# A three-block transformer stack on one core: casts moved to ScalarE, q and k spread piece by piece, loads behind the first spreading, and another order of products in the last batch

## The chip, the core and the metric

The kernel runs on one core of one Trainium2 chip. The metric is the device time of one execution in microseconds (us). The core has five engines that work side by side: TensorE (PE, matrix products), VectorE (DVE), ScalarE (ACT), GpSimd (POOL) and SyncE (SP, which here only issues transfers). Each engine takes its instructions in the order in which the program lists them. An instruction starts when it has come to the head of its engine's list and the semaphores that it waits for have come.

## What is computed

Four batches of 256 rows by 512 columns go through four layers, each added to its input after a normalisation of the rows: attention A, an expert layer, attention B, and the same expert layer again. Cut to what matters:

```python
x = x + attn_a(layernorm(x))   # qkv product, clip, row norm of q and k, 32 heads of 16, causal softmax with a slope per head, product with Wout
x = x + ffn(layernorm(x))      # x @ W_base.T + bias, plus 2 of 8 experts of rank 16, chosen by a softmax over 8 logits
x = x + attn_b(layernorm(x))   # like attn_a: 32 heads of 16, causal, biases on q, k, v and output, no norm, no slope
x = x + ffn(layernorm(x))
```

Both attentions run over the 256 positions of a batch.

## The kernel before

The work is cut into eight stages g: stages 0 to 3 are the four batches through attention A and the expert layer, stages 4 to 7 the four batches through attention B and the expert layer. A stage has two tiles t of 128 rows. The operands of the large products are split into a high and a low part, so that a chunk of 128 of the 512 inner columns is three passes on PE (lines 638 to 640). The first stage's qkv product is not split (line 661).

The heads are 16 wide. q and k are split into three bf16 pieces each (high, middle, low: `piece_high` on ACT, `piece_rest` on DVE, `piece_mid` and `piece_low` on POOL), and transfers then spread these pieces over the partitions of `qt` and `kt` so that one product of a head has all six pairs of pieces: `expand` (lines 600 to 608) for one half n of the heads, q or k, waits for the low piece and issues six transfers of 128 KB. In stage 0 k's are issued from ACT's queue (`expand_k`, lines 832 to 838), everything else from SP. A half has landed when all its twelve transfers have.

Per head there is `s` (lines 702 and 703, PE), whose row maxima `s_max` takes (line 1154, DVE); then `peak_pieces` (POOL), `peak_turn` (PE), `peak_copy` and the transfer `peak_rows` (ACT). Per pair of heads there is `st` (lines 721 and 723, PE), `exp` (line 934, ACT), `mask` (line 1055, POOL), and per two pairs `pv` (line 747, PE), `o_copy`, `o_turn`, `o_norm`. After the heads come `at` (line 763) with its split into high and low, the product `wo` with `wo_out` (line 1186), the second norm (`ln2_stats`, `ln2_power`, `ln2_norm`), `x2t` and its split, the product `h` (lines 791 and 792) with the logits and the experts' first factors, the routing (`h_out` to `route_weight`, lines 1201 to 1249), `hwt` with its split, and the product `ffn` with five chunks, of which the last needs the routing. `ffn_out` (line 1259) adds it to x2 and `y_store` stores it. The product's results lie in two banks of `ps_mm` that the units of work take in turn: a unit waits until the unit two before it has been read (`wait_mm_free`).

x2 is the residual: `x2_load` brings it, from stage 4 on `x2_bias` (line 1069, POOL) adds a row, `x2_plus` (line 1063) adds another after the norm.

The order of the work on every engine comes from a planner in the kernel itself. `work()` lists the steps with their engine, an assumed length and what they come after; `order_of_work()` gives each a rank, adds to it a number per kind of step from a table (SHIFT: a first number, and one that is multiplied by the stage), and then lets every engine take the ready step of lowest rank. The engines' programs are the plan in that order, so the table decides what stands between what, in all stages. SP's list begins with fixed transfers: x, the constants, the twelve chunks of the first qkv weight, the constant rows of `qt` and `kt`, and three broadcast rows (`load_rows`, line 577). The later weight chunks (`w_load`, 12 to 40) pass through six slots, each cast on ACT (`w_high`, line 847) and subtracted on DVE or POOL (`w_low`, `w_low_pool`).

Of the kernel before, what the change touches and what calls it, by code (L numbers as in the profile page):

```python
# [61 lines left out]
SHIFT = dict(at=(-171.6, -0.79), at_high=(-60.1, 1.29), at_low=(-8.3, 0), exp=(-145.4, -1.05), expand=(170, -1.28),
             expand_k=(-189.2, -0.91), ffn=(13.2, -0.15), ffn_out=(173.5, 0), h=(16.5, 0.57), h_out=(-72.3, -2.06),
             hwt=(-102.1, -0.22), hwt_high=(54.8, -0.64), hwt_low=(338.5, 0.32), land_expand=(-4.4, 0),
             land_expand_k=(16.9, 0), land_w_load=(12.3, 0), land_x2_load=(-3.2, 0), land_x_load=(-6.6, -0.18),
             land_y_store=(6.6, -0.17), lift=(-99.4, 1.42), ln1_norm=(332.5, -0.25), ln1_power=(190.3, -0.95),
             ln1_stats=(387.1, 0), ln2_norm=(-72.1, -0.56), ln2_power=(23.3, 0), ln2_stats=(-161.4, 0.58),
             mask=(-66.1, -1.45), o_copy=(-80.7, -0.34), o_norm=(1.1, 0.46), o_turn=(-48, -0.27),
             peak_copy=(610.6, -0.56), peak_pieces=(-63.6, -0.09), peak_rows=(21.5, 1.09),
             peak_turn=(-167.3, -0.78), piece_high=(-215.9, -0.11), piece_low=(-88.9, 0.35),  # L70
             piece_mid=(203, -0.61), piece_rest=(-194.6, 0.06), pv=(12.3, 0), qk_norm=(369.2, 0),
             qk_power=(-2.2, 0.15), qkv=(11.2, -0.9), qkv_out=(-13.7, 0), route_exp=(-368.2, 2.25),
             route_max=(-23, -2.08), route_rank=(-449.7, 0), route_weight=(-481.1, 1.61), s=(-2.7, 0.43),
             s_max=(-327.1, -0.45), small_constants=(-185, 0), st=(-16.3, 0.83), turn=(-95.9, 0.73),
             w_high=(-320.9, 0), w_load=(68.8, -0.07), w_low=(50.4, -2.4), w_low_pool=(58.7, -0.9),
             wo=(-34.2, 1.48), wo_out=(49.1, 0.7), x2_bias=(-30.7, 0), x2_load=(45.2, 0.32), x2_plus=(-84.9, 0.14),
             x2t=(-47.9, -0.71), x2t_high=(248.5, -1.65), x2t_low=(-232.6, -0.79), x_load=(45.7, 0.81),
             xt=(-79, 0.43), xt_high=(-49.3, -0.18), xt_low=(-52.6, -1.81), y_store=(-94.2, 0.64))
# [7 lines left out]
def work():  # L86
# [6 lines left out]
    def spread(g, n, u):  # L93
        return ("expand", g, n, u) if g or not u else ("expand_k", g, n)
# [9 lines left out]
    for n in range(3 * KC, N_B + KC):  # L104
        add("w_load", (n,), "SP", 0.46, ([("x_load", 1)] if n == 3 * KC else []) +
            [lows(n - STAGED)] +
            ([("qkv", 0, 1, (n - STAGED) // KC, KC - 1)] if n < 3 * KC + STAGED else []), landing=4.0)
    for n in range(N_B + KC):
# [3 lines left out]
        if n >= N_B:  # L112
# [3 lines left out]
            0.69 if on_vector(n) else 1.27, [("w_high", n)])  # L116
    add("constants_in", (0,), "queue", 2.3, [("piece_in", 3 * KC - 1)])
    add("small_constants", (0,), "DVE", 0.5, [("constants_in", 0)])
    for g in range(STAGES):
# [4 lines left out]
            [("xt", b, 1), ("y_store", g - NB, 1)] + ([("piece_in", 3 * KC - 1)] if g == 1 else []), landing=4.0)  # L124
# [126 lines left out]
def order_of_work(shift=SHIFT, load=LOAD):  # L251
# [1123 lines left out]
```

## Time and profile before

| | |
|---|---|
| median of 3 runs | 525.54 us (525.36 to 529.44) |
| the profiled execution | 526.57 us |
| its span, first to last instruction | 524.7 us |
| PE busy | 474.2 us, 90% |
| DVE busy | 362.3 us, 69% |
| ACT busy | 265.3 us, 51% |
| POOL busy | 270.7 us, 52% |
| DMA | 50.58 MB, mean 96 GB/s |

All times of rows are us from the start of the span. A matmul's end is modelled, so a busy PE also covers short waits between dependent products. The granted clock is given as a share of full speed: 1.00 is 2.4 GHz and 0.50 is 1.2 GHz. In brackets stands how long the engine had been idle and who released it.

### The profile page before, as it was taken

How to read it: one execution, taken by the hardware profiler on the slowest of the kernel's cores; microseconds unless marked ns; L12 is line 12 of the kernel's file. 1: busy time of each engine (PE TensorE's matmuls, PEld its weight loads, DVE VectorE, ACT ScalarE, POOL GpSimd, SP SyncE). 2: the span in 40 equal slices, each digit the busy share in tenths (PEclk: the TensorE clock that was granted, in tenths of full speed). 3: DMA queues.
4: the chain of work that ended last, by engine and by line, in shares of the span. 5: the costliest groups of instructions: out<-in, count | busy, mean ns of one | idle time of the engine just before them, and what ended most of it. 6: DMA issues, size and time to landing. Idle time of an engine off the chain costs nothing.

```text
span 524.7 us, 11407 instructions
## 1 busy us (share of the span) xinstructions
PE 474.2 (90%) x3784; PEld 347.5 (66%) x3784; DVE 362.3 (69%) x1553; ACT 265.3 (51%) x490; POOL 270.7 (52%) x513
## 2 busy tenths in 40 slices
PE   3992599889999999979999989999999999999766
PEld 1451277557766776768677877788778877676455
DVE  3662677678849998876965896859576866685233
ACT  5574086737752787635534546436444643164320
POOL 4688168727641785337434375358334643463330
PEclk9997599999999999999999999999999999999778
DMA  8929821540057006470325113430433041400101
GB/s 271 171 90 262 195 81 34 151 123 3 3 142 213 11 23 205 144 196 1 96 75 166 41 50 96 132 93 11 134 98 87 25 118 57 128 3 23 62 0 41
DMA packets 42850, 50.58 MB, mean 96 GB/s; under 512 B 6140, under 2 KB 31484, under 8 KB 42748
## 3 DMA queue, kind: packets, MB, share of 16 engines
q1 hardware_dynamic: 39432, 47.89, 32.8%
q10 hardware_dynamic: 3360, 1.97, 1.7%
q8 instruction: 31, 0.51, 0.4%
q14 instruction: 27, 0.22, 0.1%
HBM read 20.08 MB, written 4.19 MB: 46 GB/s over the span
## 4 chain that ended last, share of the span: by engine, by line
PE 61%; DVE 15%; DMA 8%; POOL 6%; ACT 5%; issue 4%; ACTq 1%; POOLq 0%; DVEq 0%
PE ps_mm L638 11%; PE ps_mm L639 10%; PE ps_mm L640 10%; PE ps_pv L747 8%; DVE masked L1154 5%; PE ps_st L721 4%; PE ps_s L703 3%; DMA xa<-x 3%; PE ps_tr L645 3%; PE ps_s L702 3%; DMA qt<-nmt 2%; DMA kt<-pieces_t 2%; PE ps_pv L645 2%; PE ps_st L723 2%; PE ps_mm L791 2%
## 5 line engine op out<-in xcount | busy, mean ns | idle before, releaser
L1154 DVE CUSTOM_DVE_ANT_0 masked<-ps_s,cbf 128x128 f32<-128x128 f32 (+1 forms) x512 | 153.0, 352 | 36.4 <-PE ps_s L703 35.4
L934 ACT ACTIVATE pt<-ps_st 128x768 f32<-128x768 f32 x128 | 103.5, 809 | 65.7 <-PE ps_st L723 48.0
L1055 POOL TENSOR_SCALAR_AFFINE_SELECT pt<-pt 128x512 f32<-128x512 f32 x128 | 82.7, 647 | 104.5 <-ACT pt L934 104.2
L702 PE MATMUL ps_s<-kt,qt 109*128 109x128 bf16 x256 | 54.4, 227 | 15.2 <-DMA kt<-pieces_t 12.5
L703 PE MATMUL ps_s<-kt,qt 109*128 109x256 bf16 x256 | 63.7, 280 | 0.0
L721 PE MATMUL ps_st<-qt,kt 112*128 112x256 bf16 x256 | 57.0, 276 | 5.6 <-DMA qt<-nmt 4.2
L747 PE MATMUL ps_pv<-pt,v 128*17 128x256 f32 (+1 forms) x1024 | 54.7, 331 | 4.7 <-DVE on L1171 2.6
L723 PE MATMUL ps_st<-qt,kt 112*128 112x128 bf16 x256 | 49.0, 218 | 0.0
L638 PE MATMUL ps_mm<-wq_h,xt_h 128*128 128x512 f32 x104 | 48.1, 462 | 0.2 <-issue 0.2
L702 PEld LDWEIGHTS ps_s<-kt,qt 109*128 109x128 bf16 x256 | 24.6, 98 | 35.6 <-issue 21.4
L943 ACT ACTIVATE ot<-ps_pv 128x256 f32<-128x256 f32 x64 | 24.4, 382 | 40.0 <-PE ps_pv L747 39.7
L747 PEld LDWEIGHTS ps_pv<-pt,v 128*17 128x17 f32 x1024 | 23.9, 97 | 29.3 <-issue 9.6
L1154 DVE DVE_READ_ACCUMULATOR2_ANT pm<- 128x1 f32 x512 | 42.4, 83 | 0.0
L639 PE MATMUL ps_mm<-wq_l,xt_h 128*128 128x512 f32 x104 | 41.5, 399 | 0.0
L640 PE MATMUL ps_mm<-wq_h,xt_l 128*128 128x512 f32 x104 | 41.4, 398 | 0.0
L721 PEld LDWEIGHTS ps_st<-qt,kt 112*128 112x128 bf16 x256 | 24.8, 97 | 24.6 <-issue 17.0
L638 PE MATMUL ps_mm<-xt_h,wq_h 128*128 128x256 f32 x128 | 40.0, 313 | 0.0
L1030 POOL TENSOR_TENSOR pieces_t<-rest,pieces_t 128x512 bf16<-128x512 f32 x32 | 37.2, 1164 | 2.7
L639 PE MATMUL ps_mm<-xt_l,wq_h 128*128 128x256 f32 x128 | 36.0, 281 | 0.0
L640 PE MATMUL ps_mm<-xt_h,wq_l 128*128 128x256 f32 x128 | 36.0, 281 | 0.0
L1026 POOL CAST pieces_t<-rest 128x512 bf16<-128x512 f32 x32 | 20.3, 635 | 18.2 <-DVE rest L1136 17.1
L638 PE MATMUL ps_mm<-wb_h,at_h 128*128 128x512 f32 x64 | 29.4, 460 | 0.0
(134 smaller groups left out, 1160.0 us busy)
## 6 DMA issues: line engine op xcount, KB each, us to landing
qt<-pieces_t SPq DMA_DIRECT2D x96, 128.0 KB
kt<-pieces_t SPq DMA_DIRECT2D x84, 128.0 KB
stage<-wqkv SPq DMA_DIRECT2D x18, 256.0 KB, 3.9
xa<-x SPq DMA_DIRECT2D x4, 512.0 KB, 7.2
stage<-wout SPq DMA_DIRECT2D x8, 256.0 KB, 4.2
x<-x SPq DMA_DIRECT2D x4, 512.0 KB, 4.3
mid<-x SPq DMA_DIRECT2D x8, 256.0 KB, 2.5
xa<-mid SPq DMA_DIRECT2D x4, 512.0 KB, 4.3
```

What stands on the lines that cost most here:

```text
L638: pe.matmul(dst, a_h(c), b_h(c), start=start, stop=False)
L639: pe.matmul(dst, a_h(c), b_l(c), start=False, stop=False)
L640: return pe.matmul(dst, a_l(c), b_h(c), start=False, stop=stop)
L702: pe.matmul(bank[:, 0:P], qt[0:PEAK, h, 0:P], kt[0:PEAK, h, 0:P], start=True, stop=True)
L703: pe.matmul(bank[:, P:3 * P], qt[0:PEAK, h, P:2 * P], kt[0:PEAK, h, :], start=True, stop=True)\
L721: pe.matmul(bank[:, 0:3 * P].rearrange("p (b q) -> p b q", b=3)[:, 0:3:2, :], kt[0:ROWS, h, 0:P], qt[0:ROWS, h, :].rearrange("p (b q) -> p ...
L723: ins = pe.matmul(bank[:, P:2 * P], kt[0:ROWS, h, P:2 * P], qt[0:ROWS, h, P:2 * P], start=True, stop=True)
L747: ins = pe.matmul(ps_pv[32 * j:32 * j + HD + 1, cols], v[:, g % 2, part, h, :], rhs, start=part == 0, stop=part == 1, skip_group_check=Tru ...
L934: nc.scalar.activation(pt[:, p % PT_RING, :, :], ps_st[:, :].rearrange("p (e f) -> p e f", e=2)[:, :, 0:SEQ + P], ACT.Exp, scale=HD ** -0. ...
L1030: nc.gpsimd.tensor_tensor(part(pieces_t[:, u, 2, :, :], g, t), rest_of(g, u), part(pieces_t[:, u, 1, :, :], g, t), ALU.subtract)\
L1055: nc.gpsimd.affine_select(out=w, in_=w, compare_op=ALU.is_ge, fill=0.0, base=0, pattern=[[0, 4], [1, P]], channel_multiplier=-1).then_inc( ...
L1154: ins = nc.vector.tensor_tensor_reduce(masked[:, h % 2, part], bank[:, part], cbf[:, 3 * P - keys:3 * P], 1.0, -3.0e38, ALU.add, ALU.max, ...
```

## The change

- `piece_mid` moves from POOL to ACT, in all stages (32 instructions).
- `expand` becomes two steps: `spread_high` issues the three transfers of the high piece when that is there, `spread_low` the three of the middle and low pieces, each behind its own wait. `expand_k` likewise becomes `spread_high_k` and `spread_low_k` on ACT's queue.
- The three broadcast rows leave the fixed list and become a step (`row_load`) that comes after the first stage's q has been issued; `x_load` of stage 2, `x2_load` of stage 0 and the weights from chunk 12 on are also placed behind that.
- In the last stage the residual is kept in `xa` instead of `x2`, so its load waits for the transposes of `xa` and no longer for the stores of the stage before. In the plan `wo` of the last stage does not wait for it, `ffn` of tile 0 does not wait for `h` of tile 1, and neither waits for `x2_plus`.
- SHIFT has a new number for nearly every kind, with two more for the first and the last stage; the `moves` that stand for the transfers are served in the order in which they came.

```diff
-    def spread(g, n, u):
-        return ("expand", g, n, u) if g or not u else ("expand_k", g, n)
...
-                add("piece_mid", (g, t, u), "POOL", 0.7, [("piece_rest", g, t, u)])
+                add("piece_mid", (g, t, u), "ACT", 0.56, [("piece_rest", g, t, u)])
...
+                add("spread_high" + kind, own, queue, 1.95, [("piece_high", g, 1 if a else n, u),
+                                                             ("st", b, PAIRS * (n + 1) - 1)])
+                add("spread_low" + kind, own, queue, 1.95, [("piece_low", g, 1 if a else n, u), ("spread_high" + kind, *own)])
...
-        add("x2_load", (g,), "SP", 0.5, [("y_store", b, 1)] if g else [("turn", 0, 1, 1)], landing=4.0)
+        add("x2_load", (g,), "SP", 0.5, [("xt", g, 1)] if g == STAGES - 1 else [("y_store", b, 1)] if g else [("turn", 0, 1, 1), ("spread_low", 0, 1, 0)], landing=4.0)
...
-                first = [("x2t_low", g, t), ("x2_plus", g, t), lows(N_LOW - 1), ("h", g, 1)]
+                first = [("x2t_low", g, t), lows(N_LOW - 1)] + ([] if ends else [("x2_plus", g, t)]) + ([] if ends and t == 0 else [("h", g, 1)])
...
-SHIFT = dict(at=(-171.6, -0.79), at_high=(-60.1, 1.29), at_low=(-8.3, 0), exp=(-145.4, -1.05), expand=(170, -1.28),
+SHIFT = dict(at=(-2.4, 0.62, -18.2, 1.6), at_high=(-143.3, 0.3, -0.7), at_low=(150.8, 0.27, -4.1, 8.2),
...
+            def spread(g, n, u, low):
+
+                t = NT - 1 if g < NB else n
                 if g:
                     sp.wait_ge(S["st_done"], NP * (g - 1) + PAIRS * (n + 1))
-                heads = slice(WIDE * GH * n, WIDE * GH * (n + 1))
                 for r, piece in enumerate((PIECES_Q, PIECES_K)[u]):
-                    sp.dma_start((qt, kt)[u][r:FENCE:SLOTS, heads, :], pieces_t[:, u, piece, WIDE * n:WIDE * (n + 1), :])\
+                    if (piece > 0) == low:
+                        sp.wait_ge(S[("piece_high", "piece_mid", "piece_low")[piece]], turn_no(g, t, u))
+                        sp.dma_start((qt, kt)[u][r:FENCE:SLOTS, half(n), :],
+                                     pieces_t[:, u, piece, WIDE * n:WIDE * (n + 1), :]).then_inc(S[f"qk_in{n}"], 16)
```

The order in which SP issues its first transfers, before, from the end of the fixed list on (`row<-rows` are the broadcast rows, `stage<-wout` and the like the later weights, `qt<-pieces_t` q's spreading):

```order
L622 DMA kt<-const2 16x8192
L577 DMA row<-rows 128x512 x3
L584 DMA xa<-x 128x2x512
L573 DMA stage<-wout 128x512 x3
L592 DMA x2<-x 128x2x512
L573 DMA stage<-wout 128x512
L573 DMA stage<-wbase 128x512 x4
L607 DMA qt<-pieces_t 16x8x512 x6
L584 DMA xa<-x 128x2x512
L607 DMA qt<-pieces_t 16x8x512 x6
```

And with the change (`qt<-pieces_t x12` is all of stage 0's q; k's are on ACT's list in both):

```order
L675 DMA kt<-const2 16x8192
L628 DMA xa<-x 128x2x512
L654 DMA qt<-pieces_t 16x8x512 x12
L628 DMA xa<-x 128x2x512
L621 DMA row<-rows 128x512 x3
L638 DMA x2<-x 128x2x512
L616 DMA stage<-wout 128x512 x4
L616 DMA stage<-wbase 128x512 x4
L616 DMA stage<-wgate 128x136 x4
L628 DMA xa<-x 128x2x512
```

The broadcast rows, the residual and the weight chunks from 12 on now stand behind the whole of q, where six of the weights and the residual stood ahead of it.

PE around the first heads, before (`ps_s` lines are heads, `ps_mm` lines a chunk of stage 1's qkv; the piece begins at head 9 of stage 0):

```order
L702 MATMUL ps_s<-kt,qt 128x128
L703 MATMUL ps_s<-kt,qt 128x256
L702 MATMUL ps_s<-kt,qt 128x128
L703 MATMUL ps_s<-kt,qt 128x256
L709 MATMUL ps_tr<-cbf,nms 128x128
L702 MATMUL ps_s<-kt,qt 128x128
L703 MATMUL ps_s<-kt,qt 128x256
L645 MATMUL ps_tr<-ident_r,qf 128x128 x4
L638 MATMUL ps_mm<-wq_h,xt_h 128x512
L639 MATMUL ps_mm<-wq_l,xt_h 128x512
L640 MATMUL ps_mm<-wq_h,xt_l 128x512
```

With the change, from head 3 of stage 0 on (lines 753 and 754 are the heads, 689 to 691 a chunk):

```order
L753 MATMUL ps_s<-kt,qt 128x128
L754 MATMUL ps_s<-kt,qt 128x256
L689 MATMUL ps_mm<-wq_h,xt_h 128x512
L690 MATMUL ps_mm<-wq_l,xt_h 128x512
L691 MATMUL ps_mm<-wq_h,xt_l 128x512
L753 MATMUL ps_s<-kt,qt 128x128
L754 MATMUL ps_s<-kt,qt 128x256
L689 MATMUL ps_mm<-wq_h,xt_h 128x512
L690 MATMUL ps_mm<-wq_l,xt_h 128x512
L691 MATMUL ps_mm<-wq_h,xt_l 128x512
```

Where before eleven heads stood in a row ahead of the first chunk, now a chunk or a transpose stands between any two of them.

PE in the last batch, before, from the transpose of tile 1 to the first chunk of `ffn` of tile 0 and from its fourth chunk on (`ps_tr<-ident_r,on` is `x2t`, `wg` is `h`, `wb` a chunk of `ffn`, `hs` is `hwt`, `wl` the chunk that needs the routing):

```order
L645 MATMUL ps_tr<-ident_r,on 128x128 x4
L791 MATMUL ps_mm<-wg,at_h 128x272
L792 MATMUL ps_mm<-wg,at_l 128x136
...
L792 MATMUL ps_mm<-wg,at_l 128x136
L638 MATMUL ps_mm<-wb_h,at_h 128x512
L639 MATMUL ps_mm<-wb_l,at_h 128x512
L640 MATMUL ps_mm<-wb_h,at_l 128x512
...
L640 MATMUL ps_mm<-wb_h,at_l 128x512
L645 MATMUL ps_tr<-ident_r,hs 128x128 x2
L638 MATMUL ps_mm<-wl_h,hw_h 128x512
L639 MATMUL ps_mm<-wl_l,hw_h 128x512
```

With the change, from the last of `h` of tile 0 to `hwt` and the chunk behind it:

```order
L843 MATMUL ps_mm<-wg,at_l 128x136
L689 MATMUL ps_mm<-wb_h,at_h 128x512
L690 MATMUL ps_mm<-wb_l,at_h 128x512
L691 MATMUL ps_mm<-wb_h,at_l 128x512
L696 MATMUL ps_tr<-ident_r,on 128x128 x4
L689 MATMUL ps_mm<-wb_h,at_h 128x512
...
L691 MATMUL ps_mm<-wb_h,at_l 128x512
L842 MATMUL ps_mm<-wg,at_h 128x272
...
L843 MATMUL ps_mm<-wg,at_l 128x136
L696 MATMUL ps_tr<-ident_r,hs 128x128 x2
L689 MATMUL ps_mm<-wl_h,hw_h 128x512
```

The first four chunks of `ffn` of tile 0 stand now ahead of `h` of tile 1 and no longer between it and `hwt`.

## Rows read from the trace of the kernel before

**Rows 1.** Busy time by stretch and granted clock (69.40, 114.50: first exp of stages 0, 1).

```profile
core 0: us, PE busy (x) PEld busy (x) DVE busy (x) ACT busy (x) POOL busy (x), PEclk, DMA share, GB/s
0.00:43.95 43.95, 33.04 (x104) 17.27 (x104) 23.55 (x42) 25.94 (x48) 30.07 (x50) 1.00 0.73 190
43.95:56.42 12.47, 0.00 (x1) 0.03 (x2) 1.57 (x3) 4.23 (x7) 7.85 (x9) 0.63 1.12 242
56.42:69.40 12.98, 11.50 (x52) 6.29 (x53) 10.70 (x61) 3.11 (x10) 4.69 (x13) 0.57 0.56 134
69.40:114.50 45.10, 40.96 (x369) 27.11 (x366) 35.54 (x174) 30.95 (x56) 28.89 (x60) 1.00 0.34 102
114.50:489.20 374.70, 363.61 (x3159) 278.01 (x3158) 279.53 (x1246) 195.90 (x360) 191.44 (x371) 1.00 0.30 85
489.20:503.00 13.80, 10.52 (x48) 7.21 (x48) 4.22 (x10) 2.58 (x4) 4.20 (x6) 0.75 0.12 38
503.00:514.70 11.70, 8.68 (x32) 7.36 (x33) 5.07 (x18) 2.25 (x5) 3.59 (x5) 0.57 0.00 0
514.70:524.70 10.00, 5.93 (x25) 4.26 (x24) 2.16 (x4) 0.38 (x1) 0.00 (x0) 1.00 0.15 54
```

**Rows 2.** Timeline of the opening: start, length, engine, line, operation, tiles, idle before.

```profile
10.25 1.56 SPq L577 DMA_DIRECT2D row<-rows  x3
...
27.23 0.69 DVE L1091 BATCH_NORM_STATS2 st<-xa 128x6 f32<-128x512 f32 x1 [2.11 <-DMA xa<-x]
...
37.42 0.63 ACT L897 ACTIVATE pieces_t<-rest 128x512 bf16<-128x512 f32 x1
...
39.13 4.76 SPq L607 DMA_DIRECT2D qt<-pieces_t  x6
...
42.11 4.03 ACTq L837 DMA_DIRECT2D kt<-pieces_t  x6
...
56.42 0.26 PE L702 MATMUL ps_s<-kt,qt 109*128 109x128 bf16 x1 [12.47 <-DMA kt<-pieces_t]
```

**Rows 3.** DMA queues from 46 to 56 us: q1 is SP's, q10 is ACT's; packets, MB, share.

```profile
q1 hardware_dynamic: 1252, 1.42, 64.5%
q10 hardware_dynamic: 1074, 0.98, 46.1%
```

**Rows 4.** Groups of instructions by line: busy us, mean ns, idle before and its releasers.

```profile
L1154 DVE CUSTOM_DVE_ANT_0 masked<-ps_s,cbf 128x128 f32<-128x128 f32 (+1 forms) x512 | 153.0, 352 | 36.4 <-PE ps_s L703 35.4
...
L1026 POOL CAST pieces_t<-rest 128x512 bf16<-128x512 f32 x32 | 20.3, 635 | 18.2 <-DVE rest L1136 17.1 <-DVE rest L1142 0.9
...
L897 ACT ACTIVATE pieces_t<-rest 128x512 bf16<-128x512 f32 x16 | 10.1, 631 | 0.4
```

**Rows 5.** Timeline of the last batch, from the last pairs of heads to the end.

```profile
490.77 1.43 PE L747 MATMUL ps_pv<-pt,v 128*17 128x256 f32 x16 [1.11 <-POOL pt L1055]
...
492.51 2.49 POOL L1069 TENSOR_TENSOR x<-x,row 128x512 f32<-128x512 f32 x2 [1.80 <-DMA x<-mid]
...
495.78 0.69 DVE L1178 TENSOR_TENSOR at_l<-ps_tr,at_h 128x512 fp32r<-128x512 f32 x1 [1.83 <-ACT at_h L949]
...
497.47 0.51 PE L638 MATMUL ps_mm<-wo_h,at_h 128*128 128x512 f32 x1
...
509.57 0.59 PE L791 MATMUL ps_mm<-wg,at_h 128*128 128x272 f32 x1 [1.47 <-DVE at_l L1101]
...
511.39 0.73 PE L638 MATMUL ps_mm<-wb_h,at_h 128*128 128x512 f32 x1
...
514.63 0.42 DVE L1249 TENSOR_TENSOR hs<-hs,pr 128x256 f32<-128x256 f32 x1
...
517.08 0.50 PE L638 MATMUL ps_mm<-wl_h,hw_h 128*128 128x512 f32 x1 [0.93 <-DVE hw_l L1253]
...
517.88 0.39 PE L638 MATMUL ps_mm<-wb_h,at_h 128*128 128x512 f32 x1
...
521.60 0.69 DVE L1259 TENSOR_TENSOR x<-ps_mm,x 128x512 f32<-128x512 f32 x1 [2.82 <-PE ps_mm L640]
```

More of the change, by code:

```diff
@@ L57 @@
 TAKEN_BY = {"wo_out": "wo", "ffn_out": "ffn", "h_out": "h", "qkv_out": "qkv", "piece_rest": "qkv"}
+SINGLE = ("route_max", "route_exp", "route_rank", "route_weight", "hwt", "hwt_high", "hwt_low", "x_load", "x2_load")
 PRODUCTS = ("qkv", "wo", "ffn", "h")
 LOAD = dict(PE=1.5, DVE=1.5)
-TRANSFER = dict(w_load=(0.8, 2.4), x_load=(1.5, 2.4), x2_load=(1.5, 2.4), y_store=(0.8, 1.8), expand=(2.6, 0.6),
-                expand_k=(2.6, 0.6))
-SHIFT = dict(at=(-171.6, -0.79), at_high=(-60.1, 1.29), at_low=(-8.3, 0), exp=(-145.4, -1.05), expand=(170, -1.28),
[L63 to L78, printed above, removed]
@@ L93, in spread @@
     def spread(g, n, u):
-        return ("expand", g, n, u) if g or not u else ("expand_k", g, n)
+        return ("spread_low", g, n, u) if g or not u else ("spread_low_k", g, n)
     def lows(n):
@@ L209, in work @@
             ends = g == STAGES - 1
-            first = [("at_low", g, 0 if ends else 1), ("x2_load", g)]
+            first, held = [("at_low", g, 0 if ends else 1)], [("x2_load", g)]
             if g % NB == 0:
@@ L214, in work @@
                 add("x2_bias", (g, t), "POOL", 1.28, [("x2_load", g)])
-                first.append(("x2_bias", g, t))
+                held.append(("x2_bias", g, t))
+            first += [("ffn", b, 1, KC)] if ends else held
             for c in range(KC):
@@ L218, in work @@
                     take="products" if c == 0 else None)
-            add("wo_out", (g, t), "DVE", 0.69, [("wo", g, t, KC - 1)], give="products")
+            add("wo_out", (g, t), "DVE", 0.69, [("wo", g, t, KC - 1)] + held, give="products")
             add("ln2_stats", (g, t), "DVE", 0.9, [("wo_out", g, t)])
@@ L308, in order_of_work @@
                         continue
-                    if best is None or rank[k] < best[0]:
-                        best = (rank[k], k)
+                    place = came.get(k, 0.0) if engine == "moves" else rank[k]
+                    if best is None or place < best[0]:
+                        best = (place, k)
                 if best:
@@ L346, in order_of_work @@
                         needs[u] -= 1
+                        came[u] = now
     return order, now
@@ L474, in turn_no, with sums, x2_landed, part @@
             return 2 * NT * g + 2 * t + u + 1
+        def sums(g):
+            return xa if g == STAGES - 1 else x2
+        def x2_landed(g):
+            return (S["x2_last"], 16) if g == STAGES - 1 else (S["x2_in"], 16 * (g + 1))
         def normed(g, t, u):
             return x2[:, u, :] if g == 0 and t else qf[:, u, :]
+        def part(of, g, t):
+            if g < NB:
+                return of[:, :, t * P:(t + 1) * P]
+            return of[:, 2 * t:2 * t + 2, :]
+        def rest_of(g, u):
+            return rest[:, u, :].rearrange("p (c q) -> p c q", q=P if g < NB else SEQ)
+        def half(n):
+            return slice(WIDE * GH * n, WIDE * GH * (n + 1))
         def qk_landed(g):
@@ L574, in w_load, with row_load @@
                     .then_inc(piece_in[n] if n < N_QKV_A else stage_in[slot_of(n)], 16)
-            def load_rows(n):
-                sp.dma_start(row[:, n, :], rows[n:n + 1, :].partition_broadcast(P)).then_inc(S["row_in"], 16)
+            def row_load(_):
+                for n in range(3):
+                    sp.dma_start(row[:, n, :], rows[n:n + 1, :].partition_broadcast(P)).then_inc(S["row_in"], 16)
             def x_load(g):
@@ L623, in _ @@
                     .then_inc(S["extra_in"], 16)
-            for n in range(3):
-                load_rows(n)
-            does = {"x_load": x_load, "x2_load": x2_load, "y_store": y_store, "expand": expand,
+            does = {"row_load": row_load, "x_load": x_load, "x2_load": x2_load, "y_store": y_store, "spread_high": spread_high, "spread_low": spread_low,
                     "w_load": w_load}
@@ L910, in piece_high, with piece_mid @@
                 ins.then_inc(S["piece_high"], 1)
+            def piece_mid(g, t, u):
+                act.wait_ge(S["piece_rest"], turn_no(g, t, u))
+                nc.scalar.activation(part(pieces_t[:, u, 1, :, :], g, t), rest_of(g, u), ACT.Copy).then_inc(S["piece_mid"], 1)
             def peak_copy(g, n):
```

114 lines of the change are left out of this document (72 added, 42 removed).

## The prediction

> **What bounds the kernel now.** I read the table of stretches first [rows 1]. From 114.50 us to 489.20 us PE is busy for 363.61 of 374.70 us at the full clock: the middle is PE's, and no other engine is busy there for more than 279.53 us (DVE). What PE loses lies at the two ends. Until 43.95 it is idle for 10.9 us, then from 43.95 to 56.42 it does nothing at all, and up to 69.40 it works at a clock of 0.57. From 489.20 on there are 35.5 us in which the last batch has nothing beside it, and the clock is at 0.75 and 0.57 for the first 25.5 of them. Next come the two ends in the timeline. In the opening [rows 2] PE's first head waits 12.47 us, and the releaser is the transfer that spreads k. That transfer was issued from 42.11 to 46.14, so it took 10.3 us after its last issue. SP's q transfers began only at 39.13, behind weights and residual. DVE stood 2.11 us at 27.23 for x of stage 1, which SP had issued behind three broadcast rows (10.25). In the last batch [rows 5] the chain goes from the last `pv` (490.77) over `wo` (from its third chunk on at 497.47), `h` of tile 1 (509.57 to 511.39), the routing (last DVE product from 514.63 to 515.05), the routed chunk (517.08) and five chunks of tile 1 (517.88 to 521.60) to the last `ffn_out`.
>
> **The opening: 11 us less.** The heads of stage 0 start when all twelve transfers of half 0 have landed. k is later than q, because k of tile 1 is the last thing that is turned. ACT makes its high piece at 37.42 and is done at 38.05 [rows 2]. With the change DVE's stall of 2.11 us should go, since the broadcast rows are no longer ahead of x, but two casts of 0.63 us each (the like cast on ACT [rows 4]) are now ahead on ACT, so I leave that moment at 37.5. Then come six transfers of high pieces at 4.03 / 6 = 0.67 us each, with one cast between them (42.1), a cast and a norm (43.5), and the three low transfers of half 0 (45.5). That is hardly earlier than the last issue before, 46.14. What changes is the company. Before, SP's own list moved 1.42 MB and ACT's 0.98 MB in the ten us from 46 on [rows 3], so k went at 98 GB/s, and half 0 alone is 0.79 MB. With the change half of k goes out while only q is under way. Nine transfers, 1.18 MB, must land for half 0 (the high pieces of half 1 are issued ahead of its low ones). I let a third land by 41, before x of stage 2, rows and residual start, and the other 0.79 MB at 98 GB/s: 8 us, so the heads start at 48.5 to 49. I take 48.5, that is 7.9 us earlier. Bounds: if k had the 243 GB/s of both queues, it would land some 2 us (my allowance) after its last issue, 47.5 (8.9 us earlier); if it again took 10.3 us after the last issue, 55.8 (0.6 earlier).
>
> The two queues moved 1252 and 1074 packets in the same ten us [rows 3]: nearly alike, though SP's had been issued first. The Trainium skill (DMA: Bandwidth & Descriptors, section Queues, rings and completion order) says that each DMA engine takes turns between the queues packet by packet. By that rule, with which the rows agree, k on ACT's queue still shares with rows, residual and weights from 41 on, so moving these back on SP's list helps q fully and k only in part; without it, in order of issue, k would be done by about 46.
>
> The second part of the opening is what PE does between the heads. Counted in the two orders, three chunks of stage 1's qkv stand ahead of the first `st` before, fourteen with the change. A head costs DVE two instructions of 0.352 us [rows 4], 0.70 us, and PE waits for it. Sixteen heads are 11.3 us of DVE, and with the six evictions and remainders that stand between them I make it 17, so the first `exp` comes at 65.5 instead of 69.40. A chunk is 3.72 / 5 = 0.74 us of PE at the full clock (517.88 to 521.60 [rows 5]), so eleven chunks, 8.1 us, are then gone from the first attention, which took 45.10 us with PE busy for 40.96 [rows 1]. It can't go below the others' work: DVE has 35.54 us there, ACT 30.95, POOL 28.89. Eight later weight chunks come to it (ACT casts, POOL subtracts), four middle casts leave POOL. I take 38 us. The first `exp` of stage 1, up to which both kernels have done the same products, then comes at 103.5 instead of 114.50: **11 us less**, with bounds of 4 (k late and the first attention not shortened below 42) and 15.
>
> **The cast of the middle piece: 0.** 32 instructions of 0.635 us leave POOL, 20.3 us in all, and 32 of about 0.63 us come to ACT [rows 4]. ACT is busy for 265 us, so that it goes to 285 of some 518. POOL had waited 17.1 us for DVE's remainder ahead of these casts; ACT now has this wait in its list, with `exp` queued behind it and PE behind `exp`. I cost it at nothing, because ACT was busy only half of the middle (195.90 of 374.70 us [rows 1]) and the plan puts heads' work between remainder and cast; the price without that cover is in the rivals.
>
> **The middle: 0.5 us more.** The order is another in every stage, but the products are the same. In the two orders PE changes between split products and the rest 429 times before and 461 times now. A chunk's first pass after such a change or a wait shows 0.50 or 0.51 us where one in a row shows 0.39 [rows 5], so sixteen more entries at 0.11 are 1.8 us; finer mixing lets waits end earlier. I take 0.5, from 6 less (half of the 11.1 us in which PE is idle there) to 5 more.
>
> **The last batch: 2 us more.** Two chunks of `wo` of tile 0 move ahead of the last pairs of heads. Before, they covered the split of the last `at`, ready at 495.78 + 0.69 = 496.47, but at the low clock they lasted until 497.47: 1.0 us gained. They also fill the wait of 1.11 us ahead of the last `pv`, which at 1.43 us ran slow; 0.5 for that, so 1.5 us less (0 to 2.4). Keeping the residual in `xa` gains nothing itself: its bias was done at 492.51 + 2.49 = 495.0, and `wo_out` reads it after 499.
>
> Behind that the new order loses. `h` of tile 1 now stands behind four chunks of `ffn` instead of the wait of 1.47 us at 509.57 [rows 5]. At 0.74 us they fit about that wait and the slow clock's loss; at half the clock they are 5.9 us. I put `h` of tile 1 2 us later (0 to 3.7). The routing took 517.08 - 511.39 = 5.7 us before and had these chunks as cover; now PE is idle in it. And the banks: the units now follow one another as `h` 0, `ffn` 0, `h` 1, `ffn` 1, so tile 1's `ffn` takes the bank of tile 0's and waits for its `ffn_out`, 0.69 us, where before it followed directly. Not standing behind the fourth chunk wins `hwt` 0.7. With the last five chunks at the full clock that is even, at half the clock 3.7 more; 1.5 taken. Together 3.5 more (0 to 7), with `wo` 2 more.
>
> **Sum.** The profiled execution took 526.57 us, 1.87 outside its span, and 1.03 above the median. 526.57 - 11 + 0.5 + 2 = 518.07, against the median **517.0 us**.
>
> **Rivals.**
> 1. *More is gained*: k lands by 47.5, and in the middle half of PE's 11.1 idle us goes. 517 - 4 - 6 = 507 at the far end, 511 in the middle. For it: the clock was at 0.57 until 69.40, and less idle time may hold it up. Against: fourteen chunks behind 1 us of waiting for x of stage 2.
> 2. *k stays late*: by the packets of [rows 3] SP's rows, residual and weights hold k until 53, and weights that land late hold ACT's list, where four of their casts stand ahead of a high piece. The opening then gives 4 to 6: 522 to 524, no change that counts.
> 3. *The end runs at 1.2 GHz*: the clock was down twice after idle stretches in the last batch (0.75, 0.57 [rows 1]), and now PE is idle through the routing. All of `ffn` tile 1 at half the clock and `h` later by 3.7: 7 instead of 3.5, 520.5. The Trainium skill (TensorE: Matmul & The Clock Gate, section HAM oscillation) says that gaps between bursts of products bring the clock down each time; the trace agrees with its two drops there.
> 4. *Slower: the casts hold `exp`*. The place is ACT's list: each middle cast waits for DVE with `exp` behind it. POOL's waits of 17.1 us plus 20.2 us of casts are 37 us at most; if half of it, 18, comes onto PE's path: 517 + 18 = 535. It outweighs the opening from 8.5 us on. Against it: ACT's idle half, and that PE, not ACT, sets the middle.
>
> **How the numbers follow.** My forecast has 0.48, the first rival 0.18, the second 0.18, the third 0.08, the slower one 0.08. About 1% (5.3 us) is what a measurement of this kernel tells from no change; the borders are 520.3 and 530.8. Faster gets 0.48 + 0.18 + half of the third and a little of the second: 0.74; within 1% 0.18; slower 0.08. The range leaves out the slow rival and the ends of the first: 508 to 524.
>
> **What would show it.** Right: the first head at 47 to 50 us with a wait of 3 to 6, the first `exp` of stage 1 at 100 to 106, the middle of 374.7 us changed by under 6, and in the last batch an idle PE between `h` of tile 1 and `hwt`, then a short one ahead of the last five chunks. Wrong: the first head after 53, `exp` waiting for a high piece or a cast, or PE idle in the middle for more than 17 us.

## The result, and the profile after

The changed kernel takes 527.21 us (median of 20 runs, 523.18 to 531.49), the kernel before 524.86 us (20 runs, 521.46 to 529.44) beside it: a ratio of 1.0056, 95% interval 1.0032 to 1.0081. The ratio is formed over the fast runs of both, so it is not quite the ratio of these medians. It is within 1%, and on the slow side. The forecast was 517.0 us, 508 to 524. Measured again among the experiments, the ratio was 1.0064 (1.0038 to 1.0091).

First the page of the changed kernel, busy time of each engine.

```profile
PE 469.7 (90%) x3784; PEld 342.6 (65%) x3784; DVE 362.6 (69%) x1553; ACT 284.1 (54%) x522; POOL 253.5 (48%) x481
```

ACT has 32 instructions more than before (490) and POOL 32 fewer (513): the casts moved, as the diff says. PE's records are the same 3784. Next the stretches that answer to [rows 1]: up to the last product before the first head, the wait, to the first exp of stage 0, to that of stage 1, the middle, and the last batch.

```profile
core 0: us, PE busy (x) PEld busy (x) DVE busy (x) ACT busy (x) POOL busy (x), PEclk, DMA share, GB/s
0.00:41.59 41.59, 32.47 (x104) 17.50 (x104) 23.01 (x42) 25.96 (x48) 22.52 (x42) 1.00 0.69 164
41.59:53.56 11.97, 0.01 (x2) 0.03 (x1) 3.20 (x7) 3.77 (x5) 4.52 (x11) 0.60 1.06 291
53.56:71.10 17.54, 17.12 (x100) 12.58 (x101) 14.61 (x74) 12.39 (x28) 8.89 (x15) 0.88 0.33 106
71.10:112.00 40.90, 32.69 (x320) 20.18 (x319) 30.43 (x156) 26.35 (x51) 30.04 (x57) 1.00 0.49 135
112.00:486.80 374.80, 364.19 (x3165) 275.81 (x3164) 280.04 (x1247) 210.41 (x384) 182.22 (x349) 1.00 0.30 86
486.80:500.50 13.70, 10.37 (x49) 6.86 (x47) 3.95 (x9) 2.61 (x4) 2.32 (x5) 0.75 0.00 0
500.50:512.30 11.80, 5.80 (x35) 4.82 (x35) 6.00 (x19) 2.61 (x5) 2.99 (x5) 0.97 0.00 0
512.30:523.40 11.10, 7.07 (x18) 4.84 (x18) 1.38 (x2) 0.00 (x0) 0.00 (x0) 0.72 0.13 47
```

The wait ahead of the first head is about as long as before (11.97 us against 12.47), and the head comes 2.9 us earlier. The first exp of stage 0 is later than before (71.10, was 69.40), that of stage 1 2.5 us earlier (112.0, was 114.5). The middle is the same 374.8 us. The last batch is 36.6 us long, was 35.5. The opening, in time order, against [rows 2]:

```profile
25.80 0.69 DVE L1138 BATCH_NORM_STATS2 st<-xa 128x6 f32<-128x512 f32 x1 [0.39 <-DMA xa<-x]
...
32.19 8.54 SPq L654 DMA_DIRECT2D qt<-pieces_t  x12
...
37.13 0.63 ACT L954 ACTIVATE pieces_t<-rest 128x512 bf16<-128x512 f32 x1
37.79 2.31 ACTq L888 DMA_DIRECT2D kt<-pieces_t  x3
...
40.17 2.17 ACTq L888 DMA_DIRECT2D kt<-pieces_t  x3
40.78 0.60 SPq L628 DMA_DIRECT2D xa<-x  x1
41.42 1.73 SPq L621 DMA_DIRECT2D row<-rows  x3
42.39 0.63 ACT L971 ACTIVATE pieces_t<-rest 128x512 bf16<-128x512 f32 x1 [1.65 <-issue]
43.05 4.71 ACTq L888 DMA_DIRECT2D kt<-pieces_t  x6
...
43.20 0.68 SPq L638 DMA_DIRECT2D x<-x  x1
43.99 2.71 SPq L616 DMA_DIRECT2D stage<-wout  x4
...
53.56 0.27 PE L753 MATMUL ps_s<-kt,qt 109*128 109x128 bf16 x1 [11.96 <-DMA kt<-pieces_t]
```

q is issued from 32.19 (was 39.13), k's high pieces from 37.79 and its low ones from 43.05 (all of k from 42.11 before). But from 40.78 on SP pours x, rows, residual and weights into the same rings. The queues in the ten us of [rows 3]:

```profile
q1 hardware_dynamic: 1186, 2.19, 73.5%
q10 hardware_dynamic: 1004, 0.92, 32.8%
```

ACT's queue, with k on it, moves 0.92 MB in ten us, no more than before (0.98). The packet counts are nearer to each other than the bytes again (1186 to 1004), but SP's packets are larger now, so SP gets 2.19 MB instead of 1.42. The Trainium skill (DMA: Bandwidth & Descriptors, section Queues, rings and completion order) says that each DMA engine alternates between the queues packet by packet. That would give equal counts while both queues have work; the rows come near to it.

Half 0 needs 1.18 MB of ACT's queue: its own high pieces, half 1's, and its own low ones. Up to 41 us the queue has moved 0.25 MB, up to 42.24 a third (0.40 MB), up to 52.01 all of it. From 42.24 to 52.01:

```profile
q1 hardware_dynamic: 1094, 2.03, 73.6%
q10 hardware_dynamic: 860, 0.79, 31.0%
```

That is 81 GB/s for k, and 1.5 us later, at 53.56, the first head starts.

The last batch, against [rows 5]:

```profile
488.40 0.84 PE L798 MATMUL ps_pv<-pt,v 128*17 128x256 f32 x16 [0.69 <-POOL pt L1103]
...
493.00 0.80 PE L689 MATMUL ps_mm<-wo_h,at_h 128*128 128x512 f32 x1 [1.41 <-DVE at_l L1225]
...
502.05 0.39 PE L842 MATMUL ps_mm<-wg,at_h 128*128 128x272 f32 x1 [1.55 <-DVE at_l L1148]
...
506.34 0.29 PE L842 MATMUL ps_mm<-wg,at_h 128*128 128x272 f32 x1
...
510.92 0.44 PE L696 MATMUL ps_tr<-ident_r,hs 128*128 128x128 f32 x2 [3.52 <-DVE hs L1296]
...
512.29 0.80 PE L689 MATMUL ps_mm<-wl_h,hw_h 128*128 128x512 f32 x1 [0.93 <-DVE hw_l L1300]
...
514.82 0.77 PE L689 MATMUL ps_mm<-wb_h,at_h 128*128 128x512 f32 x1 [0.87 <-DVE xa L1306]
```

Read it from the h of tile 1 (506.34) on: PE now idles 3.52 us in the routing, 0.93 ahead of the routed chunk, and 0.87 for the bank that the first tile's ffn_out (DVE L1306) frees. The five chunks behind that run partly at the low clock (0.66 granted): they take 5.4 us (514.82 to 520.24), were 3.72.

One trace of each can mislead: the changed kernel's (525.13 us) lies below its median, the first of before (526.57) above its own. So both kernels were traced again (runs e8, e15, e9, e10 below). The table cuts each trace at four points: the first statistics of q on DVE (by which the first weights have come and been used), the first exp of stage 1, the last exp, the end of the span.

| trace, us | to q's first statistics | to first exp of stage 1 | middle | last batch | span |
|---|---|---|---|---|---|
| before | 16.3 | 98.2 | 374.7 | 35.5 | 524.7 |
| before, again (e9) | 16.4 | 98.3 | 372.7 | 33.8 | 521.2 |
| before, third (e10) | 16.7 | 98.3 | 374.1 | 34.8 | 523.9 |
| changed | 16.6 | 95.4 | 374.8 | 36.6 | 523.4 |
| changed, again (e8) | 18.4 | 96.4 | 373.6 | 38.1 | 526.5 |
| changed, third (e15) | 17.6 | 96.2 | 377.1 | 38.0 | 528.9 |
| mean, changed - before | +1.1 | -2.3 | +1.3 | +2.9 | +3.0 |

The opening is shorter in each of the three traces of the changed kernel than in any of before, 2.3 us in the mean, and the last batch longer, 2.9 in the mean; so both stand clear of the scatter. The middle and the first column do not: their values overlap. The medians differ by 2.35 us, and 3.5 in the second measurement.

### The profile page after: what moved, and what is told of

It is laid out like the page before. It is cut to its first block, busy times and chain, and to the rows that moved or that the text cites. A ratio compares the mean times of both kernels' runs of the same rounds, so it can differ in the third digit from the quotient of the medians.

```text
span 523.4 us, 11435 instructions
## 1 busy us (share of the span) xinstructions
PE 469.7 (90%) x3784; PEld 342.6 (65%) x3784; DVE 362.6 (69%) x1553; ACT 284.1 (54%) x522; POOL 253.5 (48%) x481
## 4 chain that ended last, share of the span: by engine, by line
PE 68%; POOL 8%; DVE 7%; DMA 7%; issue 4%; ACT 3%; SPq 2%; ACTq 0%; POOLq 0%; DVEq 0%
PE ps_mm L689 12%; PE ps_mm L690 11%; PE ps_mm L691 11%; PE ps_pv L798 7%; PE ps_st L772 4%; PE ps_s L754 4%; PE ps_tr L696 4%; DMA kt<-pieces_t 3%; PE ps_mm L712 3%; PE ps_s L753 3%; SPq L654 2%; PE ps_mm L842 2%; PE ps_st L774 2%; PE ps_pv L696 2%; POOL pieces_t L1078 2%
## 5 line engine op out<-in xcount | busy, mean ns | idle before, releaser
L753 PE MATMUL ps_s<-kt,qt 109*128 109x128 bf16 x256 | 54.1, 225 | 17.9 <-DMA kt<-pieces_t 13.5
L798 PE MATMUL ps_pv<-pt,v 128*17 128x256 f32 (+1 forms) x1024 | 54.1, 329 | 5.4 <-DVE on L1218 3.1
L1078 POOL TENSOR_TENSOR pieces_t<-rest,pieces_t 128x512 bf16<-128x512 f32 x32 | 38.7, 1216 | 18.2 <-ACT pieces_t L971 18.2
L691 PE MATMUL ps_mm<-wq_h,xt_l 128*128 128x512 f32 x104 | 41.2, 396 | 0.0
L1213 DVE RECIPROCAL rc<-ps_pv 128x8 f32<-128x8 f32 x64 | 13.0, 203 | 32.1 <-PE ps_pv L696 31.8
```

The lines of the kernel that those rows point to most:

```text
L691: return pe.matmul(dst, a_l(c), b_h(c), start=False, stop=stop)
L753: pe.matmul(bank[:, 0:P], qt[0:PEAK, h, 0:P], kt[0:PEAK, h, 0:P], start=True, stop=True)
L798: ins = pe.matmul(ps_pv[32 * j:32 * j + HD + 1, cols], v[:, g % 2, part, h, :], rhs, start=part == 0, stop=part == 1, skip_group_check=Tru ...
L1078: nc.gpsimd.tensor_tensor(part(pieces_t[:, u, 2, :, :], g, t), rest_of(g, u), part(pieces_t[:, u, 1, :, :], g, t), ALU.subtract)\
```

## Experiments

In the diffs `behind(a, b)` puts step a right behind step b in the written order of work; wait and semaphore names are the kernel's. Ratios are against the kernel before, run beside them.

**e8, e15, e9, e10: the two kernels again.** No edit.

> The changed kernel once more, for its time beside the others on one chip and for a second profile. By the first measurement 525 to 529 and 1.003 to 1.008 of before. If TensorE's granted clock is what scatters it, a slower execution shows a low stretch that the first profile lacks, in the first attention at about 94 us as e2 and e4 had or in the last batch; if it is DMA, the landings of k or of stage 1's pieces differ by us.

> The changed kernel a third time, one trace. Expected from the two before it: third VectorE statistics at 16.3 to 18.5 us, the first exp of stage 1 95.4 to 96.4 us behind them, last exp to the end 36.6 to 38.1 us. The end is the larger part of the loss if it is again above 36.5 (the kernel before: 33.8 to 35.5 in three traces).

> The kernel before once more, for a second trace, because the first trace (526.57 us) lies above the median of its runs and the first trace of the changed kernel below its own. If the first trace of before had a long opening by chance (20.5 us at the low clock from 47.1 us), this one has a shorter low stretch there and the first exp of stage 1 is 95 to 97 us behind the third VectorE statistics, where the first trace has 98.2 and the changed kernel 95.4 to 96.4: the change then gained nothing at the opening in a usual run, and the end's cost is the whole result. If it is again 98 or more, the opening's gain of 2 to 3 us is real in every run and something else took 3 us.

> The kernel before a third time, as e9_before_again: the same two readings. The last batch (last exp to the end) is expected at 35.5 to 36.1 us as in the two traces of before's order so far, 2 us less than the changed kernel's 38.

e8: 528.13 us, 1.0064 (1.0038 to 1.0091). e15 530.67, e9 523.12 and e10 525.84 us, one run each. The guess that before's first trace had a long opening by chance is refuted: all three have 98.2 to 98.3. The opening's gain is real, 1.8 to 2.9 us, and in the mean the end's loss is larger. e10's last batch, 34.8 us, is a little under what I had expected. A stretch of 3.4 us at the low clock near 98 us is there in e8 and e15 and not in the first trace, but their first attentions (41.2 and 41.1 us) are hardly longer than its 40.9.

**e1: k's low pieces of half 0 ahead of the high ones of half 1.**

```diff
     plan, _ = order_of_work()
+    behind(("spread_high_k", 0, 1), ("spread_low_k", 0, 0))
```

> One move against the changed kernel: on ScalarE's queue the mid and low pieces of k for half 0 are issued ahead of the high pieces for half 1. Theory A (the opening term was mis-sized because half 1's high pieces, 43.7 to 48.6 us, stand ahead of half 0's low ones, which land at 53.4): the first head comes at 47.5 to 49.5 us instead of 53.56, the first exp of stage 1 at 107 to 110 instead of 112.0, and the time falls 2 to 5 us below the changed kernel's 527.2, to 522 to 525. Rival B (the first attention is paced by GpSimd with the late weight chunks, whatever k does): the first head comes as early, but the first exp of stage 1 stays within 1 us of 112.0, and the time within 1 us of 527.2.

528.37 us, 1.0061 (1.0034 to 1.0088). The first head comes at 52.3 instead of 53.56, the first exp of stage 1 at 112.1. Theory A falls: the order on ACT's queue is worth 1.3 us at the head, not 5, and nothing of it is left at the first exp of stage 1 (112.0 before this move).

**e2 and e5: the later loads held until half 0 has landed.** e2 holds x of batch 2 too, e5 does not.

```diff
             def x_load(g):
                 sp.wait_ge(S["xt_done"], v_tile(g - 1, 1))
+                if g == 2:                                  # e2
+                    sp.wait_ge(S["qk_in0"], qk_landed(0))
...
             def row_load(_):
+                sp.wait_ge(S["qk_in0"], qk_landed(0))       # e5
```

> One wait added to the changed kernel: SyncE holds x of batch 2, the rows, x2 and the later weight chunks until q and k of half 0 have landed, so that ScalarE's queue has the rings to itself. Theory A2 (sharing with SyncE's loads is what makes k late): half 0's last piece lands at 47 to 49.5 us rather than 53.4, the first head with it; the first chunk of the output projection lands at about 55 to 57 instead of 52.5. By rival B (GpSimd paces the first attention with those chunks) the first exp of stage 1 is 0 to 3 us later than 112.0 and the time 527 to 530; by A2 with the chunks hidden it is 2 to 4 us earlier and the time 523 to 525. If the first head stays at 53 or later, the queue's own order is the cause and not the sharing.

> The changed kernel with one wait, behind x of batch 2 this time: SyncE holds the rows, x2 and the later weight chunks until q and k of half 0 have landed, but not x of batch 2, for which VectorE waited 5.4 us in the run before this. Theory A2 (sharing the rings made k late, and the wait for x ate the gain): half 0 lands at 48 to 50 us, the heads then run on without a wait of over 2 us, the first exp of stage 1 comes at 107 to 110 and the time is 2 to 5 us below the changed kernel's. Rival B (from 55 us on TensorE is full with stage 1's products and then waits on GpSimd's chain, so that an earlier k buys next to nothing): first exp of stage 1 at 110.5 to 112.5, time within 1.5 us of the changed kernel's.

e2: 525.89 us, 1.0000 (0.9971 to 1.0029). Its timeline, first head and the wait behind it:

```profile
47.44 0.27 PE L755 MATMUL ps_s<-kt,qt 109*128 109x128 bf16 x1 [6.07 <-DMA kt<-pieces_t]
...
51.37 0.69 DVE L1140 BATCH_NORM_STATS2 st<-xa 128x6 f32<-128x512 f32 x1 [8.32 <-DMA xa<-x]
...
53.66 0.29 PE L755 MATMUL ps_s<-kt,qt 109*128 109x128 bf16 x1 [5.42 <-DVE pm L1203]
```

The head is 6 us earlier, and then the heads stand still for 5.42 us: DVE works in order, the statistics of batch 2's x come next in its list, and that x was one of the loads I held. My own edit had put a new wait in the place of the old, and the first exp of stage 1 comes no earlier for it (95.3 us behind q's first statistics). Yet by the ratios e2 is some 3 us faster than the changed kernel, and where it gains that this trace does not show. e5 leaves x alone: 524.00 us, 0.9989 (0.9963 to 1.0015). Its queues from 43 to 49 us, and its stretches (wait, to first exp of stage 0, of stage 1):

```profile
q10 hardware_dynamic: 1184, 1.07, 71.2%
q1 hardware_dynamic: 265, 0.51, 29.1%
```

```profile
41.18:48.80 7.62, 0.00 (x1) 0.02 (x1) 3.71 (x8) 2.28 (x4) 3.55 (x9) 0.65 1.04 264
48.80:67.80 19.00, 17.68 (x100) 12.79 (x101) 14.51 (x74) 14.22 (x29) 10.10 (x18) 0.87 0.55 183
67.80:107.90 40.10, 32.80 (x320) 20.11 (x319) 29.98 (x156) 26.51 (x50) 29.71 (x57) 1.00 0.47 137
```

Left nearly alone, ACT's queue moves 1.07 MB in 6 us, 178 GB/s, where it had 92 GB/s in the changed kernel. The first head comes at 48.80, the first exp of stage 1 at 107.90, 91.8 us behind q's first statistics instead of 95.4 to 96.4. This trace is the fastest of e5's twelve runs (518.12 us), but two other kernels below have the same wait (e11 has e1's move besides), and they agree: 92.8 in e6, 91.2 in e11. Theory A2 holds: sharing the rings with SP's moved loads was what kept k late, and by the ratios (0.9989 against 1.0056) it cost 3.5 us of the time, give or take 2. Which of the held loads did it was not tried.

**e12: the three row loads back at the front.**

```diff
+            row_load(0)
-            does = {"row_load": row_load, "x_load": x_load, ...
+            does = {"x_load": x_load, ...
```

> The changed kernel with the three row loads issued where the kernel before has them, in front of x of batch 1; x2 and the later weights stay behind the spreading. Forecast's step (the rows held x of batch 1 and with it k's pieces): VectorE's stall of 2 us for that x is back, k's pieces are issued 1 to 2 us later, half 0 lands at 54 to 55.5 by the same start, and the time is 0.5 to 2 us above the changed kernel's 527 to 528. Rival, from e5_rows_held (what k shares the rings with between 43 and 53 us decides, and the rows are 0.8 MB less of it now): half 0 lands no later than 53.5 although it is issued later, and the time is the changed kernel's or up to 2 us below.

528.00 us, 1.0056 (1.0020 to 1.0091), the changed kernel's time. In the trace DVE's stall for x of batch 1 is back (2.63 us at 27.35) and the first head comes at 54.1. The first exp of stage 1 is 98.5 us behind q's first statistics, as in the kernel before. So this one trace puts the opening's gain of 2.3 us down to the rows; the times are too scattered to show it, and neither theory can claim them.

**e4 and e7: the casts alone, both ways.** e4 is the changed kernel with the casts on GpSimd, each right ahead of its low piece; e7 is the kernel before with the casts on ScalarE, at their places in its order.

```diff
# e7 (e4 the other way round)
-                pool.wait_ge(S["piece_rest"], turn_no(g, t, u))
-                nc.gpsimd.tensor_copy(part(pieces_t[:, u, 1, :, :], g, t), rest_of(g, u))...
+                act.wait_ge(S["piece_rest"], turn_no(g, t, u))
+                nc.scalar.activation(part(pieces_t[:, u, 1, :, :], g, t), rest_of(g, u), ACT.Copy)...
```

> The changed kernel with the middle pieces cast by GpSimd again, each right ahead of its low piece; all else as in the changed kernel. Theory D (the casts on ScalarE cost time in the middle, in the runs that the profile did not catch): the time falls 1.5 to 3 us, to 524 to 526. Rival (my forecast: the casts cost nothing, and GpSimd, 9.2 us busy of 10 at 80 to 90 us, is relieved by the change): the time rises by 0 to 3 us, to 527 to 530, with the first exp of stage 1 at 112 to 115.

> The kernel before with the middle pieces cast by ScalarE, each at its place in the order of before; loads, spreading and last batch as before. Theory D2 (GpSimd paces the first attention, and the casts' move is what shortened it from 45.1 to 40.9 us, as e4_casts_pool points to with 44.8): the first attention (first exp of stage 0 to first exp of stage 1) takes 40 to 43 us, and the time is 3 to 6 us below before's, 519 to 522. Rival (my forecast: casts cost and bring nothing, as idle time of GpSimd): within 1 us of before. Rival (ScalarE's queue in before's order holds the exps behind casts): 526 to 530.

e4: 534.87 us, 1.0185 (1.0159 to 1.0210), with a first attention of 44.8 us. e7: 528.21 us, 1.0079 (1.0050 to 1.0109), with a first attention of 45.2. Each is slower than the kernel that it was made from. The middles:

```profile
117.40:494.60 377.20, 364.32 (x3165) 275.85 (x3164) 280.42 (x1248) 197.39 (x360) 197.10 (x373) 1.00 0.30 86
```

```profile
115.10:492.20 377.10, 364.96 (x3160) 277.33 (x3159) 280.45 (x1247) 208.27 (x385) 177.89 (x347) 1.00 0.30 85
```

Both are 2.4 us longer than in the first trace of their parents (374.8 and 374.7), e4 above, e7 below, with PE's work nearly the same; e7's lies outside the scatter of before (372.7 to 374.7), e4's only at the edge of the changed kernel's (373.6 to 377.1). Theory D2 falls: the casts on ScalarE alone do not shorten the first attention in before's order (45.2), nor does the new order alone (44.8 in e4); its 40.9 us come with both. A cast's price alone can't be read from these: an order fits one placement.

**e13 and e14: GpSimd relieved.** Seven late weight subtractions go to DVE; e14 does it to e11 (below).

```diff
     plan, _ = order_of_work()
+    plan = [("w_low", s[1]) if s[0] == "w_low_pool" and s[1] >= 18 else s for s in plan]
...
```

> The changed kernel with the low halves of weight chunks 18 to 24 (two of the base weights, four of the gate, one routed) subtracted by VectorE instead of GpSimd, at the same places in the order: 2 x 1.29 + 4 x 0.47 + 1.28 = 5.7 us off GpSimd's list between 72 and 97 us. Theory B2 (GpSimd's list holds the first attention): the first attention falls from 40.9 us to 36 to 39, GpSimd idles more from 87 us on, and the time is 1.5 to 4 us below the changed kernel's 527 to 528. Rival (the chain of exp, mask, product and turn does not pass through these subtractions, or VectorE, busy 6.8 of 7 us before 87, loses as much): the first attention stays at 40 to 42 and the time within 1 us.

> e11_best with the same seven subtractions on VectorE. By theory B2 1.5 to 4 us below e11's 518.0, that is 514 to 516.5; by the rival 517 to 519.

e13: 531.05 us, 1.0138 (1.0082 to 1.0195); e14: 524.24 us, 0.9979 (0.9947 to 1.0011). First the kernel before from its first head to stage 1's first exp. Then the changed kernel from its first head to stage 1's first exp, and the end of its first attention; then e13's first attention, and the same 14 us.

```profile
56.42:114.50 58.08, 52.45 (x418) 33.40 (x419) 46.24 (x235) 34.06 (x66) 33.58 (x73) 0.90 0.39 109
```

```profile
53.56:112.00 58.44, 49.81 (x418) 32.75 (x419) 45.04 (x229) 38.74 (x77) 38.93 (x71) 0.96 0.44 127
87.00:101.00 14.00, 8.81 (x109) 4.72 (x107) 5.41 (x23) 10.11 (x17) 11.73 (x26) 1.00 0.63 168
```

```profile
71.60:113.30 41.70, 33.46 (x322) 20.38 (x320) 33.14 (x163) 26.33 (x51) 26.09 (x50) 1.00 0.47 132
87.00:101.00 14.00, 9.51 (x121) 5.24 (x113) 8.56 (x37) 9.13 (x16) 7.76 (x18) 1.00 0.49 140
```

GpSimd's load there falls from 11.73 to 7.76 us and the first attention is no shorter (41.7). So GpSimd's relief did not bring what theory B2 said. It does not clear GpSimd, though, for the load went to another engine of the same chain. Followed back from 115 to 56 us, the chain that ended last goes in the changed kernel through GpSimd more than any other engine (masks 10.3%, subtractions of wbase 8.4%); in e13 GpSimd is no longer in it, but DVE, with the moved subtractions, and SP's issues of later spreadings (23.5%) are. That both kernels lose some 0.8% by it is more than the rival said, and the cause stays open: e13's trace has DVE 2.7 us busier in the first attention, but that stretch grew by 0.8 us only, and e14's, the slowest of its runs, has its loss in the middle (380.7 us, 374.9 in e11).

**e3, e6 and e11: the end in the old order, alone and with the rest.** e6 is e3 with e5's wait, e11 is e6 with e1's move.

```diff
     plan, _ = order_of_work()
+    behind(("x2t", 7, 1), ("h", 7, 0))
+    behind(("h", 7, 1), ("x2t", 7, 1))
```

> Two moves against the changed kernel, in the last batch alone: the turn of x2 and the gate product of tile 1 go back ahead of the first tile's ffn chunks, as in the kernel before. Theory C (the order of the products costs 1 to 3.5 us at the end): TensorE's idle 3.5 us ahead of the turned routing weights shrinks to under 1.5, and the time falls by 1 to 3 us, to 524 to 526. Rival (the end is not where the time went): the time stays within 0.7 us of 527.2.

> The wait of e5_rows_held together with the end order of e3_end_order. If the two act in different stretches, the gains add: e3's 3.4 us off the changed kernel's 527.2 and e5's on top. By theory A2 519 to 522; by rival B 522.5 to 524.5. Over 525 would mean that e3's gain was scatter.

> e6_held_end (rows, x2 and later weights held until k has landed; end order of before) with the move of e1_low_first (k's low pieces of half 0 ahead of the high ones of half 1). With the rings unshared the queue's order should now show: k of half 0 lands 1 to 2 us before e5's 48.7 by the same start of the opening, and the time is 0 to 2 us below e6's 521.4. If the order on the queue is worth nothing even so, within 0.7 us of e6.

e3: 523.72 us, 0.9990 (0.9961 to 1.0019), so 0.66% or 3.4 us less than the changed kernel by the ratios. Its last batch takes 34.4 us. From h of tile 1 to the routed chunk:

```profile
506.30 0.59 PE L853 MATMUL ps_mm<-wg,at_h 128*128 128x272 f32 x1 [1.47 <-DVE at_l L1159]
...
514.03 0.51 PE L700 MATMUL ps_mm<-wl_h,hw_h 128*128 128x512 f32 x1 [0.93 <-DVE hw_l L1311]
```

The wait of 1.47 us ahead of h is back, and the idle 3.52 us ahead of the turn and the 0.87 us for the bank are no longer listed: the first tile's chunks cover the routing again. e6: 521.37 us, 0.9907 (0.9870 to 0.9944): the two gains add (by the ratios 3.4 and 3.5 us alone, 7.8 together). e11: 517.96 us, 0.9894 (0.9847 to 0.9941); against e6 the gain of e1's move is inside the interval. By the ratios e11 is faster than both kernels of this case, by 1.1% and 1.6%. Its wait for the first head and its last batch:

```profile
41.60:48.30 6.70, 0.08 (x2) 0.11 (x3) 2.94 (x6) 0.81 (x1) 2.66 (x7) 0.67 0.96 242
...
482.60:515.10 32.50, 20.92 (x102) 15.29 (x99) 11.45 (x30) 5.21 (x9) 5.30 (x9) 0.89 0.04 16
```

## Why the prediction was wrong

**The opening, 11 us: wrong, 2.3 measured.** It was put together from two steps, and both failed.

- *The first head at 48.5.* It came at 53.56. The issues were where I put them. The step that failed is "I let a third land by 41, before x of stage 2, rows and residual start, and the other 0.79 MB at 98 GB/s". The third (half 0's high pieces) was issued only by 40.1 and had moved at 42.24, 1.2 us late. The other 0.79 MB went wholly beside SP's loads, at 81 GB/s, 9.8 us instead of 8. And from the last byte to the first head there were 1.5 us more, for which the 48.5 held nothing. I had counted moving SP's loads behind the spreading as taking them out of k's way. It took them out of q's way only: q was the early one, and k, the late one, met them all, with larger packets than before. e5, which keeps them away, has the head at 48.80. My second rival had said just this ("hold k until 53"), and I gave it 0.18; but it left the opening a gain of 4 to 6, twice what was measured.
- *55.0 us from the first head to the first exp of stage 1* (17 + 38). It is 58.4 us in the changed kernel, was 58.1 before, and 59.1 in e5; in the repeated traces it is 59.3 and 59.2, against 57.4 and 58.2 before. So it gained nothing, and the opening's 2.3 us are the earlier head's alone. The 17 came out (17.54); the 38 did not: the first attention takes 40.9 to 41.2 us. The failed step is that the eleven chunks, "gone from the first attention", would shorten it by 7 us. PE executes the same 418 instructions between these points in both kernels. What the earlier chunks take out of the first attention, 8.3 us of PE's busy time (40.96 to 32.69), shortens it by 4.2 us only; before it, they lengthen the way to the first exp by 4.6 us (12.98 to 17.54), where I had 17 - 13 = 4. From 87 to 101 us PE has nothing left beside the heads' own chain and is busy for 8.81 us of 14. Between the two points PE's idle time grew from 5.6 to 8.6 us, and its busy time fell by 2.6 us at the higher clock (0.96 granted instead of 0.90), so the length is nearly the same. That the chain of st, exp, mask and pv sets the pace there, with GpSimd's subtractions among the masks or without them, is argued from these rows and not shown; e13 does not decide it.

**The cast, 0:** in agreement for the change as a whole, since the middle has not moved beyond its scatter (372.7 to 374.7 before, 373.6 to 377.1 after). My fourth rival did not come: with the order planned for them, the casts cost PE nothing that shows (10.6 us idle in the middle, 11.1 before). e7 shows that in an order not planned for them they do cost, some 4 us.

**The middle, +0.5:** +1.3 in the mean of the traces, inside the -6 to +5 that I gave and inside the scatter.

**The last batch, +2:** +2.9. I had the order of ffn and h at +3.5 and wo's earlier chunks at -1.5. The first part was right: e3 takes it away and gains 3.4 us. The second is not resolved: what is left of the change in e3 ends 0.3 us sooner than the mean of before (34.4 against 34.7), in e6 (33.6) and e11 (32.5) 1 to 2 us sooner, and the traces of before differ by 1.7 us among themselves. The signs I named are in the rows: idle before the turn of the routing weights, then a short wait ahead of the last five chunks. PE at the low clock in those (0.72 for the last 11.1 us) is a part of my third rival.

**The sum.** -2.3 + 1.3 + 2.9 is +1.9, where I had -8.5. Of the 10.4 us between, 8.7 are the opening's. The later first statistics (+1.1) complete the +3.0 of the spans, but their values overlap with those of before; whether they belong to the change stays open.

Two remarks on the orders printed with the change. In the new one the first three heads still stand in a row, and some later ones in pairs, so a chunk or a transpose does not stand between any two. In the old one eight weight chunks, not six, stood ahead of q; six of them were issued right before it, from 35.13 to 38.30 us.

## What to carry to other kernels

- When loads are moved behind a transfer, ask which transfer is the last to land, not which is the first to be issued: loads moved out of the early one's way can land on the late one's. Hold them on its completion if it decides, and look at what else waits for the held loads, in every in-order list (e2).
- Work moved ahead of a stretch is not taken off the path. Between two points with the same instructions on the bounding engine only idle time and clock can be gained, so count both from point to point (here 58.1 and 58.4 us, though 8.3 us of products had left the second part).
- An order that looks idle-free can take the cover off a serial chain at the end; the cheapest place for independent products is beside that chain.

## What was not expected of the hardware

- The start scatters by itself. With the same list of first loads, q's first statistics came between 15.9 us (e12) and 19.2 us (e6), and everything behind moved with them. One trace of each kernel put the changed one 1.4 us ahead; the medians put it 2.4 behind.
- A queue's share of the rings went more nearly by packets than by bytes: two queues with 1186 and 1004 packets in ten us moved 2.19 and 0.92 MB. ACT's queue got 92 GB/s so, and 178 GB/s when the other had 265 packets in 6 us.
